# Third search aimed ahead of a norm, a selection in two parts, and routers between the chunks of the second call's experts

**Profiler page.** One profiled execution on the slowest core, in us unless ns is written; L12 is line 12 of the kernel. 1 busy time (PEld: TensorE's weight loads), 2 busy tenths in 40 slices (PEclk: granted clock), 3 DMA queues, 4 the chain that ended last, 5 costly groups with the idle time before them and its releaser, 6 DMA issues.

```text
span 705.3 us, 10453 instructions
## 1 busy us (share of the span) xinstructions
PE 694.2 (98%) x3736; PEld 337.7 (48%) x3737; DVE 466.0 (66%) x952; ACT 359.0 (51%) x467; POOL 215.7 (31%) x545
## 2 busy tenths in 40 slices
PE   6999999999999999999999999999999999999998
PEld 4444444445444444544445444444444444444445
DVE  5989777776675566647666576566746665638853
ACT  5778887535445253463535535254453545676210
POOL 3122433513315142340523315142240424344000
DMA  8797404245334152541514324252341414223542
GB/s 324 204 277 193 73 15 77 46 96 105 72 72 90 45 87 60 87 90 43 105 30 102 75 60 90 42 102 46 84 78 31 86 30 102 31 57 71 87 90 76
DMA packets 171484, 62.30 MB, mean 88 GB/s; under 512 B 163136, under 2 KB 163520, under 8 KB 171424
## 3 DMA queue, kind: packets, MB, share of 16 engines
q1 hardware_dynamic: 171424, 61.56, 40.7%
HBM read 16.97 MB, written 4.19 MB: 30 GB/s over the span
## 4 chain that ended last, share of the span: by engine, by line
PE 81%; POOL 5%; issue 4%; ACT 4%; DVE 3%; DMA 2%; SPq 0%; DVEq 0%; POOLq 0%; ACTq 0%
PE ps L624 15%; PE ps L625 15%; PE ps L626 15%; PE ps L734 11%; PE ps L738 11%; PE ps L735 11%; ACT signs L978 3%; POOL small L543 2%; DMA mem<-w_a 1%; POOL small L540 1%; POOL small L539 1%; POOL small L541 1%; DMA mem<-mem 0%; DVE mem L1371 0%; DVE tops L1373 0%
## 5 line engine op out<-in xcount | busy, mean ns | idle before, releaser
L978 ACT ACTIVATE signs<-mem,small 128x1376 bf16<-128x1376 f32 x112 | 161.4, 1441 | 147.7 <-POOL small L543 128.8
L624 PE MATMUL ps<-w_a_hi,xt_f 128*128 128x512 f16 x248 | 94.0, 379 | 0.0
L626 PE MATMUL ps<-w_a_lo,xt_f 128*128 128x512 f16 x248 | 94.0, 379 | 0.0
L735 PE MATMUL ps<-w_b_lo,pt_hi 128*128 128x512 f16 x248 | 94.0, 379 | 0.0
L625 PE MATMUL ps<-w_a_hi,xt_f 128*128 128x512 f16 x248 | 94.0, 379 | 0.0
L734 PE MATMUL ps<-w_b_hi,pt_hi 128*128 128x512 f16 x248 | 94.0, 379 | 0.0
L624 PE MATMUL ps<-w_g_hi,xt 128*128 128x512 f16 (+1 forms) x192 | 68.5, 357 | 0.1
L626 PE MATMUL ps<-w_g_lo,xt 128*128 128x512 f16 (+1 forms) x192 | 68.5, 357 | 0.0
L625 PE MATMUL ps<-w_g_hi,xt 128*128 128x512 f16 (+1 forms) x192 | 68.5, 357 | 0.0
L626 PE MATMUL ps<-w_u_lo,xt 128*128 128x512 f16 (+1 forms) x192 | 68.5, 357 | 0.0
L625 PE MATMUL ps<-w_u_hi,xt 128*128 128x512 f16 (+1 forms) x192 | 68.5, 357 | 0.0
(11 more groups left out here) (151 smaller groups left out, 1225.2 us busy)
## 6 DMA issues: line engine op xcount, KB each, us to landing
x<-x SPq DMA_DIRECT2D x14, 256.0 KB, 2.9
out<-x SPq DMA_DIRECT2D x13, 256.0 KB, 2.3
mem<-w_g SPq DMA_DIRECT2D x4, 688.0 KB, 8.2
mem<-w_u SPq DMA_DIRECT2D x4, 688.0 KB, 6.5
mem<-w_d SPq DMA_DIRECT2D x5, 512.0 KB, 7.7
mem<-w_a SPq DMA_DIRECT2D x4, 512.0 KB, 6.8
mem<-w_b SPq DMA_DIRECT2D x4, 512.0 KB, 9.1
pt_hi<-p_hi SPq DMA_TRANSPOSE x32, 3.2
```

The source lines that it names most:

```text
L624: pe.matmul(dst, x_hi, w_hi, start=start, stop=False)
L626: return pe.matmul(dst, x_hi, w_lo, start=False, stop=stop)
L735: pe.matmul(dst, x_hi[:, c, :], lo[m.name][:, c, :], start=False, stop=False)
L978: act.activation(signs[:, :], mags[h], ACT.Sign, bias=thr[h], scale=-1.0, accum_out=bal[h]).then_inc(counted[h], 1)
```

**Starting point.**

| what | value |
|---|---|
| time, median of 3 runs | 705.01 us (704.41 to 706.15) |
| profiled execution, own time | 707.09 us |
| its span | 705.3 us |
| TensorE (PE) busy | 694.2 us, 98% |
| VectorE (DVE) busy | 466.0 us, 66% |
| ScalarE (ACT) busy | 359.0 us, 51% |
| GpSimd (POOL) busy | 215.7 us, 31% |
| DMA, mean over the span | 88 GB/s |

**Computes.**

```python
x = x + 0.5 * ffn(layernorm(x), A, B, Wr)          # experts, first time
x = x + attn(layernorm(x), w_gate, w_up, w_down)   # gated, half of it zeroed
x = x + 0.5 * ffn(layernorm(x), A, B, Wr)          # the same experts again

def ffn(x, A, B, Wr):            # 64 experts of rank 16, the best 16 are used
    scores = x @ Wr.T
    top_vals, top_idx = top_k(scores, 16)
    G = scatter(softmax(top_vals), top_idx)
    h = einsum('nd,krd->nkr', x, A)
    return 2.0 * einsum('nkr,kdr->nd', h * G[:, :, None], B)

def attn(x, w_gate, w_up, w_down):   # 1376 columns
    s = silu(x @ w_gate.T)
    s[the 688 smallest |s| of each row] = 0
    return (s * (x @ w_up.T)) @ w_down.T
```

**Modification.** The lists of the DMA queue (SyncE), GpSimd, ScalarE and VectorE change their order, and TensorE's first calls are written anew. GpSimd's third search (tile 2) is aimed before the reciprocal root of the third step's norm, not after it, and takes its fourth round before that of the first step's next tile. VectorE's select is cut in two functions, with a cast of the third step's tile between them for tile 1; `v_to_lo(1)` moves up as well, and "one count sooner" is the wait taken off ahead of `p_to_lo(number[3, 0])`. TensorE gets 9 more filler matmuls, and in the second call of the experts the router of the first call stands behind two of the four chunks of the left half, the second call's own router behind all four. The transposes, casts and squares of the first tiles are put in another order on the DMA queue, on ScalarE and on VectorE.

```diff
--- before.py
+++ after.py
@@ -367,6 +367,9 @@
                     k = number[j, t]
                     if k >= 2:
                         sp.wait_ge(expert_done, k - 1)
+                    if k == 2:
+
+                        sp.wait_ge(scored, 1)
                     dst = xt_f[k % 2]
                 sp.dma_start_transpose(dst[:, :, :], halves[j]).then_inc(xt_loaded[j], 16)
 
@@ -417,9 +420,9 @@
             load_x(4)
             turn_x(1, 2)
             load_w(MG, 2)
-            turn_p_hi(0)
             turn_x(1, 3)
             load_w(MG, 3)
+            turn_p_hi(0)
             turn_p_lo(0)
             load_u(0)
             turn_p_hi(1)
@@ -427,9 +430,9 @@
             load_u(2)
             load_x(5)
             turn_p_lo(1)
-            load_u(3)
             turn_x(1, 4)
             turn_p_hi(2)
+            load_u(3)
             load_x(6)
             turn_p_lo(2)
             turn_x(2, 0)
@@ -591,11 +594,11 @@
             aim(1)
             searches(1, 0, 1, 2, 3, 4, 5)
             rstd(2, 3)
+            aim(2)
             rstd(3, 0)
-            aim(2)
-            searches(2, 0, 1, 2)
+            searches(2, 0, 1, 2, 3)
             rstd(1, LEAD + 1)
-            searches(2, 3, 4, 5)
+            searches(2, 4, 5)
             for d in range(1, FULL):
                 tile(d)
 
@@ -691,20 +694,18 @@
                                            stop=c == DC)
                 return mm
 
-            def experts(j, t, flags_of=None):
-
-
-
-                k = number[j, t]
-                e = banks_of(k)
-                x_hi = [xt_f[k % 2][:, c, :] for c in range(DC)]
-                x_lo = [xt_f[k % 2][:, DC + c, :] for c in range(DC)]
-                if j == 1 and t < TURNED:
-                    pe.wait_ge(x_lo_ready[1], t + 1)
-                else:
-                    pe.wait_ge(xt_loaded[j], 16 * (t + 1 - (TURNED if j == 1 else 0)))
+            def turned_halves(k):
+                return ([xt_f[k % 2][:, c, :] for c in range(DC)],
+                        [xt_f[k % 2][:, DC + c, :] for c in range(DC)])
+
+            def first_experts():
+
+                pe.wait_ge(x_lo_ready[1], 1)
+                experts_begun(banks_of(0), *turned_halves(0)).then_inc(expert_done, 1)
+
+            def router(k):
+                x_hi, x_lo = turned_halves(k)
                 if k == 0:
-                    experts_begun(e, x_hi, x_lo).then_inc(expert_done, 1)
                     split_done(MR, 0)
                 else:
                     pe.wait_ge(scores_read, k)
@@ -712,19 +713,31 @@
                     mm = three(bank(SCORE, KE), MR, c, slice(0, KE), x_hi[c], x_lo[c],
                                c == 0, c == DC - 1)
                 mm.then_inc(scored, 1)
-                if k == 0:
-                    return
-                if k > 1:
-                    pe.wait_ge(routed_ready, k if k > LEAD - 1 else k - 1)
-                for o in range(2):
-                    if o and flags_of is not None:
-                        sum_flags(flags_of)
-                    for c in range(DC):
-                        mm = three(bank(e + o), MA, c, slice(o * BANK, (o + 1) * BANK),
-                                   x_hi[c], x_lo[c], c == 0, c == DC - 1)
-                    if o == 0 and k == len(calls) - 1:
-                        mm.then_inc(expert_begun, 1)
-                mm.then_inc(expert_done, 1)
+
+            def expert_half(k, o, first=0, end=DC):
+
+                x_hi, x_lo = turned_halves(k)
+                for c in range(first, end):
+                    mm = three(bank(banks_of(k) + o), MA, c, slice(o * BANK, (o + 1) * BANK),
+                               x_hi[c], x_lo[c], c == 0, c == DC - 1)
+                return mm
+
+            def experts(j, t, norms_of=None, flags_of=None):
+
+
+
+                k = number[j, t]
+                pe.wait_ge(xt_loaded[j], 16 * (t + 1 - (TURNED if j == 1 else 0)))
+                router(k)
+                if norms_of is not None:
+                    norms(norms_of)
+                pe.wait_ge(routed_ready, k if k > LEAD - 1 else k - 1)
+                mm = expert_half(k, 0)
+                if k == len(calls) - 1:
+                    mm.then_inc(expert_begun, 1)
+                if flags_of is not None:
+                    sum_flags(flags_of)
+                expert_half(k, 1).then_inc(expert_done, 1)
 
             def two_turned(dst, m, chunks, x_hi, x_lo, x_lo_loaded, upto, fresh=False):
 
@@ -841,7 +854,7 @@
             pe.wait_ge(const_made, 4)
             turn(0)
             norms(MA, 0, 1)
-            busy(9)
+            busy(14)
             norms(MA, 1, 2)
             busy(15)
             norms(MA, 2, 3)
@@ -849,11 +862,16 @@
             norms(MA, 3)
             turn(1)
             norms(MR)
-            busy(11)
-            experts(1, 0)
-            experts(1, 1)
-            norms(MB)
-            experts(1, 2)
+            busy(15)
+
+            first_experts()
+            pe.wait_ge(x_lo_ready[1], 2)
+            expert_half(1, 0, end=DC // 2)
+            router(0)
+            expert_half(1, 0, DC // 2)
+            router(1)
+            expert_half(1, 1).then_inc(expert_done, 1)
+            experts(1, 2, norms_of=MB)
             experts(1, 3)
             combine(1, 0, fresh=True)
             norms(MG)
@@ -1035,13 +1053,13 @@
             x_to_hi(1, 2)
             square(MB, 0)
             square(MB, 1)
+            exps(0)
             square(MB, 2)
             square(MB, 3)
-            exps(0)
+            x_to_hi(1, 3)
+            p_to_hi(0)
+            exps(1)
             square(MG, 0)
-            p_to_hi(0)
-            x_to_hi(1, 3)
-            exps(1)
             square(MG, 1)
             split_hi(MB, 0)
             split_hi(MB, 1)
@@ -1059,9 +1077,9 @@
             split_hi(MG, 0)
             square(MU, 2)
             p_to_hi(3)
+            x_to_hi(2, 0)
+            square(MU, 3)
             split_hi(MG, 1)
-            square(MU, 3)
-            x_to_hi(2, 0)
             split_hi(MG, 2)
             split_hi(MG, 3)
             for n in range(len(MU.pieces)):
@@ -1356,11 +1374,10 @@
                                          op0=ALU.mult, op1=ALU.mult).then_inc(val_ready, 1)
 
             def select(t):
-
-
-
-
-
+                select_begun(t)
+                select_ended(t)
+
+            def select_begun(t):
 
                 h = t % 2
                 mag = mags[h]
@@ -1370,6 +1387,15 @@
                     dve.wait_ge(v_lo_ready, t)
                 link(dve.scalar_tensor_tensor(out=masked[:, 0:I], in0=mag, scalar=thr[h], in1=mag,
                                               op0=ALU.is_le, op1=ALU.mult))
+
+            def select_ended(t):
+
+
+
+
+
+
+                h = t % 2
                 link(dve.max(cand8, masked[:, 0:I]))
                 link(dve.scalar_tensor_tensor(out=rank2, in0=cand8[:, 0:1], scalar=thr[h], in1=bal[h],
                                               op0=ALU.is_equal, op1=ALU.add))
@@ -1499,22 +1525,22 @@
             split_lo(MA, 0)
             split_lo(MA, 1)
             split_lo(MA, 2)
+            split_lo(MA, 3)
+            turned_to_lo(1)
+            split_lo(MR, 0)
             norm_apply(1, 2)
-            split_lo(MA, 3)
-            split_lo(MR, 0)
-            turned_to_lo(1)
             make_unscale(unscale_r, "r")
+            norm_stats(1, 3)
+            x_to_lo(1, 2)
             read_scores(0)
             choose(0)
-            x_to_lo(1, 2)
-            norm_stats(1, 3)
+            norm_apply(1, 3)
             route(0)
             read_scores(1)
             apply_route(0)
-            norm_apply(1, 3)
+            x_to_lo(1, 3)
             choose(1)
             read_norm(MB)
-            x_to_lo(1, 3)
             p_to_lo(0)
             route(1)
             read_scores(2)
@@ -1528,9 +1554,9 @@
             split_lo(MB, 3)
             norm_apply(1, 4)
             p_to_lo(1)
+            x_to_lo(1, 4)
             route(2)
             apply_route(2)
-            x_to_lo(1, 4)
             read_scores(3)
             choose(3)
             p_to_lo(2)
@@ -1541,12 +1567,12 @@
             apply_route(3)
             norm_apply(2, 0)
             split_lo(MG, 0)
+            x_to_lo(2, 0)
             p_to_lo(3)
+            read_norm(MU)
+            add_ffn(1, 1)
+            norm_stats(2, 1)
             split_lo(MG, 1)
-            x_to_lo(2, 0)
-            add_ffn(1, 1)
-            read_norm(MU)
-            norm_stats(2, 1)
             make_unscale(unscale_g, "g")
             split_lo(MG, 2)
             read_scores(4)
@@ -1615,21 +1641,21 @@
             norm_stats(2, 3)
             add_down(0)
             norm_stats(3, 0)
-            select(1)
+            norm_apply(2, 3)
             norm_apply(3, 0)
-            norm_apply(2, 3)
+            select_begun(1)
             x_to_lo(3, 0)
+            select_ended(1)
             mask(1)
             check(1)
             gated(2)
```

(5 more changed lines are left out.)

**Predicted.** TensorE was taken to bound the kernel, busy for 98% of the span. The terms 1.6 + 0.75 + 0.5 - 0.1 - 0.3 gave about 2.4 us less: 702.6 us, range 700.9 to 704.6.

**Effect.** The kernel needs nearly the same time, 0.37% less.

| kernel | median | runs | range |
|---|---|---|---|
| before | 705.62 us | 6 | 704.41 to 706.27 |
| with the change | 702.93 us | 6 | 702.74 to 703.74 |

The ratio is 0.9963, with a 95% interval from 0.9952 to 0.9973: about 2.7 us less, between 1.9 and 3.4. The same kernel was timed a second time later, and gave 0.9977 (0.9968 to 0.9986), 1.6 us less. Both intervals hold 0.9968 to 0.9973.

What follows compares the result with a forecast made beforehand.

Steps and rivals of the forecast that it cites:

- its three gains: Tile 1's down projection wait, 1.6 us; faster clock at the start, 0.75 us; wait for first scores, 0.5 us.
- The wait of 1.6 us ahead of tile 1's down projection goes nearly all: Ahead of tile 1's down projection: earlier third search and split selection let ScalarE cast sooner, 1.6 us less.
- the forecast had about two: Third search on ScalarE: the second counting comes about two microseconds sooner.
- the forecast had 1.8: ScalarE's cast of tile 1's masked values: near 133.7 instead of 135.47.
- The clock rises sooner with more filler, worth 0.75 us as an even chance: First experts: filler closes gaps, clock may rise before they start; about 1.5 us at even chance, so 0.75 us.
- The 0.1 us set against the longer filler: At the start: the longer filler matmuls give back about 0.1 us.
- the forecast had 1.5: First experts at the fast clock end near 20 us and not at 21.8, worth about 1.5 us.
- The routers between chunks take away the wait of 0.5 us for the scores: TensorE's first calls: routers placed between chunks remove the wait for the first scores, 0.5 us.
- The later preparation takes back 0.3 us: Later preparation steps are close behind TensorE, so 0.3 us is taken off the gain.
- The slower way: Later matrices: second expert matrix's preparation slips, combining the first call waits about 3 us, 706.5 us; chance of slower 0.07.

Runs made afterwards that it cites:

- the kernel without the new start: Third search's part and longer filler, other start lists as before, against the kernel before: 703.50 against 705.20 us, ratio 0.9970 (0.9958 to 0.9982).

**Why the time fell as forecast, though only one of its three gains was in the measured time.**

The main cause is the third search (that of tile 2) aimed ahead of the norm, with VectorE's selection cut in two and its casts beside it moved up; these parts were not timed apart. That part alone took the kernel from 705.03 to 703.53 us (ratio 0.9976, 0.9967 to 0.9985); everything else without it left it at 705.08 us (ratio 1.0002, 0.9993 to 1.0010). The whole change, timed twice, gave the ratios 0.9963 and 0.9977.

**The wait of 1.6 us ahead of tile 1's down projection goes nearly all.** Right, in mechanism and size. Before, the starts of the matmuls on either side of it stood 1.99 us apart, where 0.22 is the pace: 1.77 us were lost there, against 1.5 us measured by the medians and 1.7 us by the ratio. ScalarE counts three times for the third search before it casts tile 1's masked values. Before, the mask was final 2.71 us ahead of the cast; after, 0.40 us, and TensorE doesn't wait.

It came out as forecast although no stall of GpSimd was removed. These are the counts, the two long passes of VectorE (the first of its selection, and the mask) and the GpSimd operation beside the second pass, on the timeline of the kernel before:

```profile
122.90 1.65 DVE L1371 SCALAR_TENSOR_TENSOR mem<-mem,small 128x1376 f32<-128x1376 f32 x1
...
125.65 1.44 ACT L978 ACTIVATE signs<-mem,small 128x1376 bf16<-128x1376 f32 x1 [3.79 <-POOL small L530]
...
129.12 1.64 DVE L1389 SCALAR_TENSOR_TENSOR mem<-mem,small 128x1376 f32<-128x1376 f32 x1
129.37 1.61 POOL L543 TENSOR_SCALAR small<-small,steps 128x1 f32<-128x1 f32 x1
131.01 1.44 ACT L978 ACTIVATE signs<-mem,small 128x1376 bf16<-128x1376 f32 x1 [2.53 <-POOL small L543]
...
134.02 1.44 ACT L978 ACTIVATE signs<-mem,small 128x1376 bf16<-128x1376 f32 x1 [0.96 <-POOL small L543]
```

and of the kernel after:

```profile
120.56 1.44 ACT L996 ACTIVATE signs<-mem,small 128x1376 bf16<-128x1376 f32 x1 [0.70 <-POOL small L533]
...
122.62 1.65 DVE L1388 SCALAR_TENSOR_TENSOR mem<-mem,small 128x1376 f32<-128x1376 f32 x1
...
125.53 1.44 ACT L996 ACTIVATE signs<-mem,small 128x1376 bf16<-128x1376 f32 x1 [2.16 <-POOL small L546]
...
127.59 1.65 DVE L1415 SCALAR_TENSOR_TENSOR mem<-mem,small 128x1376 f32<-128x1376 f32 x1
127.86 1.43 POOL L544 TENSOR_TENSOR small<-small 128x1 f32<-128x1 f32 x1
129.76 1.44 ACT L996 ACTIVATE signs<-mem,small 128x1376 bf16<-128x1376 f32 x1 [2.19 <-POOL small L546]
```

Before, GpSimd's first small operation of the reciprocal root held 1.54 us while VectorE ran the first pass, and a step of the search 1.61 us beside the mask. After, the root falls ahead of the first pass and takes 0.32 us, and two steps of the search hold in its place, 1.60 us beside the first pass and 1.43 us beside the mask. What was won is the first count, which starts before the first stall and no longer stands behind it. The kernel after as a whole is 1.97 us ahead there (by the first gate matmul of tile 2); beyond that, the first count starts 3.1 us sooner, the second 3.5 us where the forecast had about two, and the cast 2.3 us, where the forecast had 1.8. The Trainium skill, in Trainium Architecture — The Big Picture, section What this means for kernel authors, says that VectorE and GpSimd contend for a shared port pair, as an exclusive lock; the trace agrees in that each of the four held operations ends 0.05 to 0.22 us behind the end of VectorE's pass, where their like take 0.2 to 0.3 us beside none.

**The clock rises sooner with more filler, worth 0.75 us as an even chance.** This step failed. The forecast took the pace of one profiled execution, 0.43 us between matmuls of 512 columns until 18.3 us, for a property of the kernel. With the filler unchanged and only the third search moved, the matmuls stood 0.22 us apart from the first one. With the longer filler alone the time was 705.05 against 705.03 us (ratio 0.9997, 0.9988 to 1.0005), and the whole change with the old filler measured 0.9978, like the whole change timed again. The 0.1 us set against the longer filler was not seen either. The two paces are those of TensorE's two clock levels, 1.2 and 2.4 GHz (512 columns in 0.43 and in 0.22 us); the granted clock that the profile shows is 1.00 in both stretches, so only the pace tells them apart. The Trainium skill (TensorE: Matmul & The Clock Gate, What's actually happening) lets the gate follow how busy the engine has been recently; by that, as by the forecast, the gaps closed should help. No run here shows it, since of eight profiled executions only the one of before started slow, and two with the short filler did not.

The size was right all the same, for an execution that does start slow. From the first expert matmul to the gates of tile 2 the slow start took 92.25 us, and the same kernel with only the longer filler, in an execution that started fast, 90.88 us: 1.4 us, where the forecast had 1.5. Preparation moved with it: ScalarE's first count of the first search came 63.0 us behind the first expert matmul, against 61.3. What failed is the premise that the kernel usually starts so. Whether the longer filler makes slow starts rarer stays open: of 51 executions of the kernel before that were timed beside the experiments, 3 lay over 1.5 us above their median, and of 44 with the longer filler none did, but one with the short filler that lay 1.7 us above its median started fast.

**The routers between chunks take away the wait of 0.5 us for the scores.** Right where it was read, and larger. With the new order of the start (routers, transposes, casts and squares), the third call's router came 11.31 us behind the first expert matmul, against 12.37 us with the start of before: a lead of 1.06 us. But as a gain in time it failed: at the gates of tile 2 the count is 91.00 against 90.87 us.

**The later preparation takes back 0.3 us.** Mis-sized: it took back all of the 1.06 us. The trace names three places. ScalarE's second cast of routed values waits for a transpose that takes 5.87 us from issue to landing, behind the load of the last piece of the gate matrix that the change put ahead of it. In the chain of waits of the kernel after:

```profile
28.58 5.87 DMA pt_hi<-p_hi
```

and ScalarE's line on its timeline, where without the new start that cast follows with no wait:

```profile
34.53 1.06 ACT L980 ACTIVATE p_hi<-routed 128x1024 f16<-128x1024 f32 x1 [2.47 <-DMA pt_hi<-p_hi]
```

The high and low halves of matrix B come behind it, and the first combine waits for them: by its end the lead is 0.4 us. Then VectorE, busy for about 90% of the time from 24 to 70 us, stands idle for a norm that the change moved ahead of other work, and ScalarE for VectorE:

```profile
55.58 0.16 DVE L1200 COPY small<-ps 128x1 f32<-128x1 f32 x1 [1.28 <-PE ps L641]
```

```profile
72.02 1.35 ACT L1008 ACTIVATE mem<-mem 128x1376 f32<-128x1376 f32 x1 [0.83 <-DVE mem L1353]
```

The first count of the first search then starts 61.7 us behind the first expert matmul, against 61.5 us with the third search's part alone, 61.3 us with the longer filler alone and 61.0 us with both. The product of tile 1 hangs from that search, and TensorE, now ahead, waits for it at the gates of tile 2 (0.28 us). At the gates of tile 1, 71.07 against 71.38 us behind the first expert matmul, 0.3 us of the lead were left; at those of tile 2 none. That the lead is lost is shown by the runs; which of the three places matters most was read from traces and not tested.

**The slower way**, preparation slipping until the first combine waits some 3 us, was the right place and too large. ScalarE does stand idle for the third tile (2.39 us), but the first combine loses little: two matmul starts there come 0.22 and 0.33 us late, 0.55 us in all. The 706.5 us given for this way, without its working, come out within 0.1 us only if the third search still gives its 1.6 us and the start gives nothing.

The forecast of 2.4 us thus met the first measurement of 2.7 us with one term of 1.6 us that held, and the nearness of the two totals is luck. The rest of that measurement was not seen again: the second gave 1.6 us, and the kernel without the new start the same time as the one with it.

**What to carry to other kernels.**

Credit an idle gap of the bounding engine only if every other chain that it will meet later moves with it. Here a lead of 1.06 us, won early and ahead of a stretch in which VectorE was about 90% busy, was spent at later places where the two hand over. So look for the last wait before the steady state; here that was the one worth money. And before pricing a slow stretch at the start, look whether it stands in more than one execution: its price can be right and still be missing from the median.

**What the runs showed of the hardware.**

The clock's rise is not fixed by the instruction list. With one list, 11 filler matmuls took 1.34 us in one execution and 0.77 us in another, and the fast pace began at 18.3 us in the one and ahead of 12.1 us in the other. The slow start cost 1.4 us by the gates of tile 2 (92.25 against 90.88 us from the first expert matmul). A small GpSimd operation beside a long VectorE pass isn't avoided by reordering alone: 1.54 and 1.61 us on the root and on a step of the search before, 1.60 and 1.43 us on two steps of the search after.
